# One-hot table reads of a DLRM tower on one core: tables loaded in 1 KB pieces, first-tile order written out, relative ids for the first two halves

### What is the reference?

```python
e = stack([tbl_f[ids[:, f]] for f in range(27)], axis=1)      # 2048 x 27 x 128
z = einsum("bnd,bmd->bnm", e, e), lower triangle without the diagonal   # 351 pairs
h = concatenate([z, dense_ctx], axis=1)                       # 351 + 16
h = maximum(h @ W_top1 + b_top1, 0)                           # 512
h = maximum(h @ W_top2 + b_top2, 0)                           # 256
y = h @ W_top3
```

### What was edited?

1. Tables are loaded two chunks (1 KB a partition) at a time for the first 112 partitions, and the last 13 partitions in one load: five loads for a table of 1,000 rows and six for one of 1,250, in place of two.
2. In the first tile the reads of the seven one-hot tables stand as 3, 2, 1, 1 and 0 ahead of the five quads, where they stood as 2, 1, 1, 1 and 2.
3. For the first 17 one-hot reads (of the first four tiles) ScalarE first turns the ids into floats, the partition's first row minus the id, in place. VectorE then compares them with a constant, where it compared integer ids with a number for each partition.
4. ScalarE makes the high part of a table after the copy of the read before, not ahead of the copy of the read.

```diff
--- before.py
+++ after.py
@@ -99,6 +99,10 @@
     assert all(tables[f].shape[0] == ROWS * c and c % GROUP == 0 for f, c in zip(ONE_HOT, CH))
     assert SLOTS >= LOOK * max(GROUPS)
     SPLIT = 112
+
+    PIECE = 2
+    LANDED = [16 * (c // PIECE + 1) for c in CH]
+    assert all(c % PIECE == 0 for c in CH)
     RAW = max(CH) * D
     RAWS = HT * TILE // 2 * (32 + FEATS) // RAW
 
@@ -152,7 +156,8 @@
         for q in range(QUADS):
             mine = hots[len(hots) * q // QUADS:len(hots) * (q + 1) // QUADS]
             if t == 0:
-                out += hots[len(hots) * (q + 1) // (QUADS + 1) if q else 0:len(hots) * (q + 2) // (QUADS + 1)]
+
+                out += hots[EARLIER[q - 1] if q else 0:EARLIER[q]]
             out.append(("quad", t, q))
             out += dots[q] if q < len(dots) else []
             out += after[q]
@@ -162,6 +167,8 @@
                     out.append(("ring", t - 1))
         return out
 
+    EARLIER = (3, 5, 6, 7, 7)
+    assert EARLIER[-1] == READ_IN_HALF[0] and len(EARLIER) == QUADS
     HOT0 = [("hot", 0, o) for o in hots_of(0)]
     END = [("dots", T - 1, 0), ("ring", T - 1), ("dots", T - 1, 1), ("layer2", T - 2), ("flat", T - 1),
            ("layer1", T - 1), ("layer2", T - 1)]
@@ -175,6 +182,8 @@
     for _, _, o in HOTS:
         BEFORE.append(BEFORE[-1] + GROUPS[o])
     READ = {step: n for n, step in enumerate(HOTS)}
+
+    RELATIVE = len(HOT0) + len(hots_of(1))
 
     EARLY = len(HOT0) + IDS
 
@@ -279,6 +288,7 @@
         staged = [sem(f"staged{o}") for o in range(O)]
         high_ready = sem("high_ready")
         low_ready = sem("low_ready")
+        ids_relative = sem("ids_relative")
         ids_loaded = [sem(f"ids_loaded{b}") for b in range(IDS)]
         hot_built = sem("hot_built")
         hot_used = sem("hot_used")
@@ -324,8 +334,10 @@
 
                     sp.wait_ge(low_ready, o)
                 rows = tables[ONE_HOT[o]].rearrange("(p c) d -> p (c d)", p=ROWS)
-                for a, b in ((0, SPLIT), (SPLIT, ROWS)):
-                    sp.dma_start(raw(o, a, b), rows[a:b, :]).then_inc(staged[o], 16)
+                for c in range(0, CH[o], PIECE):
+                    sp.dma_start(raw(o, 0, SPLIT)[:, c * D:(c + PIECE) * D],
+                                 rows[0:SPLIT, c * D:(c + PIECE) * D]).then_inc(staged[o], 16)
+                sp.dma_start(raw(o, SPLIT, ROWS), rows[SPLIT:ROWS, :]).then_inc(staged[o], 16)
 
             sp.dma_start(idx[:, 0, :], idx_rows[:, 0, :]).then_inc(idx_first, 16)
             for o in range(SHARED + 1):
@@ -393,7 +405,7 @@
                 out = bank_of(("hot", h, o))
                 whole = h == 0 and o >= WHOLE
                 if whole:
-                    pe.wait_ge(staged[o], 32)
+                    pe.wait_ge(staged[o], LANDED[o])
                 elif h == FIRST[o] or h == 1 and o >= WHOLE:
                     pe.wait_ge(low_ready, o + 1)
                 for i in range(GROUPS[o]):
@@ -527,16 +539,22 @@
             def build(n):
                 _, _, o = HOTS[n]
                 of = ids[0:ROWS, n % IDS, :]
-                dve.wait_ge(ids_loaded[n % IDS], 16 * (n // IDS + 1))
+                if n < RELATIVE:
+                    dve.wait_ge(ids_relative, n + 1)
+                else:
+                    dve.wait_ge(ids_loaded[n % IDS], 16 * (n // IDS + 1))
                 for i in range(GROUPS[o]):
                     k = BEFORE[n] + i
                     if k >= SLOTS:
                         dve.wait_ge(hot_used, k - SLOTS + 1)
                     for c in range(GROUP):
                         chunk = i * GROUP + c
-                        done = dve.tensor_scalar(one_hot[0:ROWS, k % SLOTS, c, :], of,
-                                                 row_of[0:ROWS, KINDS.index(CH[o]), chunk:chunk + 1], None,
-                                                 ALU.is_equal)
+                        columns = one_hot[0:ROWS, k % SLOTS, c, :]
+                        if n < RELATIVE:
+                            done = dve.tensor_scalar(columns, of.bitcast(F32), float(-chunk), None, ALU.is_equal)
+                        else:
+                            done = dve.tensor_scalar(columns, of, row_of[0:ROWS, KINDS.index(CH[o]), chunk:chunk + 1],
+                                                     None, ALU.is_equal)
                     done.then_inc(hot_built, 1)
 
             def place_dense(t):
@@ -618,9 +636,18 @@
         @block.scalar
         def _(act):
             def split_high(o):
-                act.wait_ge(staged[o], 32)
+                act.wait_ge(staged[o], LANDED[o])
                 act.copy(tbl[0:ROWS, 0, AT[o]:AT[o + 1], :],
                          raw(o, 0, ROWS).rearrange("p (c d) -> p c d", d=D)).then_inc(high_ready, 1)
+
+            def relative_ids(n):
+
+                act.wait_ge(ids_loaded[n % IDS], 16 * (n // IDS + 1))
+                if n == 0:
+                    act.wait_ge(rows_ready, len(KINDS))
+                kind = KINDS.index(CH[HOTS[n][2]])
+                act.activation(ids[0:ROWS, n % IDS, :].bitcast(F32), ids[0:ROWS, n % IDS, :], ACT.Identity,
+                               bias=row_of[0:ROWS, kind, 0:1], scale=-1.0).then_inc(ids_relative, 1)
 
             def copy_hot(h, o):
                 n = READ["hot", h, o]
@@ -677,19 +704,24 @@
                                    ACT.Relu).then_inc(h1_ready, 1)
 
             AHEAD = 3
+            LEAD = 2
             for o in range(AHEAD):
                 split_high(o)
+                relative_ids(o)
             for kind, *of in ORDER:
                 if kind == "hot":
                     n = READ["hot", of[0], of[1]]
-                    if n + AHEAD < WHOLE:
-                        split_high(n + AHEAD)
-                    elif n in SPLIT_AT:
-                        split_high(SPLIT_AT[n])
                 if kind == "quad":
                     copy_quad(*of)
                 elif kind == "hot":
                     copy_hot(*of)
+
+                    if AHEAD <= n + LEAD < WHOLE:
+                        split_high(n + LEAD)
+                    elif n + 1 in SPLIT_AT:
+                        split_high(SPLIT_AT[n + 1])
+                    if AHEAD <= n + LEAD < RELATIVE:
+                        relative_ids(n + LEAD)
                 elif kind == "ring":
                     copy_ring(*of)
                 elif kind == "flat":
```

### Where does the old version spend its time?

The page is one execution under the profiler, slowest core; times in us unless marked ns, Lnnn a source line. Parts: engine busy times, 40 slices in busy tenths (PEclk is TensorE's granted clock), DMA queues, the critical chain, the costliest instruction groups (busy, mean ns, idle before and its releaser), DMA issues.

```text
span 379.6 us, 9954 instructions
## 1 busy us (share of the span) xinstructions
PE 345.5 (91%) x4035; PEld 321.3 (85%) x4035; DVE 293.5 (77%) x821; ACT 153.5 (40%) x217; POOL 269.4 (71%) x287
## 2 busy tenths in 40 slices
PE   0787877699999999999999999999999999999985
PEld 0676766588999999998999999998999999998874
DVE  4985598598688968898689969798689869793432
ACT  3352554434343453434343453534243453533421
POOL 6777787777777777777777777777777777777400
PEclk9988999999999999999999999999999999999999
DMA  6994316963233333423333333324333343221100
GB/s 182 254 233 126 85 50 173 194 187 93 79 95 85 79 83 82 96 69 95 80 95 84 79 83 85 94 69 94 84 90 86 76 88 84 77 57 51 36 2 1
DMA packets 22988, 36.38 MB, mean 96 GB/s; under 512 B 6224, under 2 KB 17120, under 8 KB 22944
## 3 DMA queue, kind: packets, MB, share of 16 engines
q0 software_dynamic: 8896, 18.24, 19.9%
q1 hardware_dynamic: 14048, 17.52, 18.1%
HBM read 35.73 MB, written 0.01 MB: 94 GB/s over the span
## 4 chain that ended last, share of the span: by engine, by line
PE 75%; POOL 15%; issue 5%; DMA 2%; ACT 2%; DVE 1%; ACTq 0%; DVEq 0%
PE embT_ps L410 35%; PE gram_ps L442 13%; POOL emb L379 13%; PE h_ps L470 11%; PE h_ps L494 7%; PE embT_ps L420 6%; PE flat_ps L453 2%; DMA emb<-in_tbl,idx 2%; POOL flatT L379 2%; ACT embT L634 1%; DVE flat L568 1%; DMA idx<-in_idx_rows 0%; PE h_ps L481 0%; PE flat_ps L481 0%; DVE flat L569 0%
## 5 line engine op out<-in xcount | busy, mean ns | idle before, releaser
L379 POOL DMA_INDIRECT emb<-in_tbl,idx x272 | 262.7, 966 | 83.9 <-issue 81.8
L537 DVE TENSOR_SCALAR one_hot<-ids,row_of 125x256 fp32r<-125x256 int32 x658 | 204.6, 382 | 15.9 <-PE embT_ps L410 10.9
L410 PE MATMUL embT_ps<-one_hot,tbl 125*128 125x256 f32 x1284 | 180.5, 295 | 13.5 <-DVE one_hot L537 12.2
L410 PEld LDWEIGHTS embT_ps<-one_hot,tbl 125*128 125x128 f32 x1284 | 164.9, 193 | 19.1 <-issue 11.8
L634 ACT COPY embT<-embT_ps 128x256 f32<-128x256 f32 x77 | 48.2, 626 | 134.1 <-PE embT_ps L410 127.1
L642 ACT COPY embT<-embT_ps 128x512 f32<-128x512 f32 (+1 forms) x80 | 81.0, 1015 | 11.9 <-PE embT_ps L420 11.9
L568 DVE STREAM_TRANSPOSE flat<-gram_ps 128x864 f32<-128x864 f32 x31 | 33.5, 1082 | 42.7 <-PE gram_ps L442 41.1
L442 PEld LDWEIGHTS gram_ps<-embT 128*59 128x59 f32 x1984 | 56.2, 134 | 9.7 <-ACT embT L634 4.0
L442 PE MATMUL gram_ps<-embT 128*59 128x54 f32 x1984 | 60.3, 217 | 3.8 <-ACT embT L634 2.3
L420 PE MATMUL embT_ps<-ident,emb 128*128 128x128 f32 x272 | 43.4, 274 | 11.4 <-DMA emb<-in_tbl,idx 11.4
L420 PEld LDWEIGHTS embT_ps<-ident,emb 128*128 128x128 f32 x272 | 31.8, 141 | 13.5 <-DMA emb<-in_tbl,idx 12.8
(11 more groups left out here) (47 smaller groups left out, 86.7 us busy)
## 6 DMA issues: line engine op xcount, KB each, us to landing
ids<-in_ids_hot SPq DMA_DIRECT2D x77, 128.0 KB
emb<-in_tbl,idx POOLq DMA_INDIRECT x272, 3.1
embT<-in_tbl SPq DMA_DIRECT2D x5, 448.0 KB
w_sb<-in_tbl SPq DMA_DIRECT2D x3, 560.0 KB
w_sb<-in_W_ring SPq DMA_DIRECT2D x1, 756.0 KB
w_sb<-in_W_top SPq DMA_DIRECT2D x1, 512.0 KB
h1T<-in_tbl SPq DMA_DIRECT2D x1, 448.0 KB
w_sb<-in_tbl SPq DMA_DIRECT2D x1, 448.0 KB
```

Of the source, the lines that this page charges most:

```text
L379: pool.indirect_dma_start(gathered_row(t, s), None, tables[f][:, :], bass.IndirectOffsetOnAxis(ap=idx[:, t, f:f + 1], axis=0),).then_inc(g ...
L410: mm = pe.matmul(out[:, 0:HN], tbl[0:ROWS, part, AT[o] + chunk, :], one_hot[0:ROWS, k % SLOTS, c, :], start=(chunk == 0 and part == 0), st ...
L537: done = dve.tensor_scalar(one_hot[0:ROWS, k % SLOTS, c, :], of, row_of[0:ROWS, KINDS.index(CH[o]), chunk:chunk + 1], None, ALU.is_equal)
```

### How long did it take before?

| | before |
|---|---|
| median of 3 runs | 383.41 us (381.43 to 383.69) |
| the profiled execution | 381.41 us, span 379.6 us |
| PE busy | 345.5 us (91%) |
| DVE busy | 293.5 us (77%) |
| POOL busy | 269.4 us (71%) |
| ACT busy | 153.5 us (40%) |
| mean granted TensorE clock | 0.991 |
| chain that ended last | PE 75%, POOL 15%, issue 5%, DMA 2%, ACT 2%, DVE 1% |

### What was predicted before the run?

TensorE bounds most of the run, busy 218.44 of 220 us from 120 to 340 us. Gains of at most 1.7 us (0.70 wait, near 1.0 reads), counted as 1.1 us, gave 383.4 - 1.1 = 382.3 us, range 379.6 to 386.3 us.

### What happened to the run time?

The kernel now needs 1.1% more time.

| | before | after |
|---|---|---|
| median | 381.85 us (380.12 to 384.54, 10 runs) | 386.43 us (382.98 to 388.31, 10 runs) |
| ratio | | 1.0109, 95% interval 1.0068 to 1.0149 |
| profiled execution | 381.41 us, span 379.6 us | 386.20 us, span 384.4 us |
| PE / DVE / ACT / POOL busy | 345.5 / 293.5 / 153.5 / 269.4 us | 348.6 / 282.4 / 160.3 / 271.4 us |

What follows compares the result with a forecast made beforehand.

Steps and rivals of the forecast that it cites:

- Gathers come at GpSimd's own pace, so the change only alters how long TensorE idles: Up to 81 us, gathers issue about one each 1.25 us; earlier reads or tables change only TensorE's idling before 81.08 us.
- The sum: Whole run: 383.4 us less 1.1 us, counted from at most 1.7 us of gains, gives 382.3 us.
- The strongest way to a slower kernel: a third of 14 builds stretches a gather by 0.8 us, 4 us, 387.2 us: Before 81 us, constant compares might stretch gathers, adding 4 us; chance 0.13 for slower by over 1%.
- The weights' load starts 3 us sooner and crowds a gather less: 0.7 us back: Last table split about 3 us sooner, so the 75.77 us weight load crowds the 75.05 us gather less: 0.70 us.
- The two one-hot reads give back 0.46 + 0.51 us: Reads at 81.67 and 84.84 us fall from 3.10 and 3.15 to 2.64 us: near 1.0 us.
- The order of the first tile and the pieces: First tile's order: nothing should reach the end; smaller table loads move the same bytes.

### Why was the prediction wrong?

**The main cause.** TensorE waits for gathered rows up to about 80 us and is all but full from 90 to 340 us, so what is lost ahead of 90 us is lost for good. The change made GpSimd's gathers late in that part: the one that TensorE needs for the third quad of the third tile ended 2.86 us later, and landed later still. A gather that begins under an operation of VectorE on a whole table is held until 0.80 to 0.83 us behind the end of that operation, and more gathers met one. Two experiments show the weight of it. The kernel before with idle work on GpSimd and nothing else, so that the gather ended 1.7 us later, took 385.1 us against 382.2 (1.0076, interval 1.0042 to 1.0110). And with the subtraction (1.23 or 1.49 us) replaced by a shorter compare (0.75 or 0.89 us) the long gathers cost 1.4 us in place of 5.1, and the changed kernel fell from 386.4 to 382.8 us (ratio to the kernel before 1.0006, interval 0.9966 to 1.0046), while the same edit in the kernel before gave 0.9984 (0.9954 to 1.0013), nothing that can be told apart. How the whole loss divides between this, the landing of the gathers, the pieces and the clock stays open.

**Where the 4.8 us between the two profiled spans lie.** The third quad of the third tile is turned 3.76 us late (79.02 against 75.26 us): 2.86 us are the gather's end, 0.90 us are its landing (5.16 us after its end in place of 4.26 us). From that turn to the next quad's TensorE took 6.42 us in place of 5.82, of which 0.70 had been a wait: the dots alone took 2.95 in place of 1.94 us at a lower clock. From there to the first turn of the fourth tile it took 5.58 in place of 6.75 us, and 0.99 us of that are the two one-hot reads. 3.76 + 0.60 - 1.17 = 3.19 us. The remaining 1.6 us come in the last products, again at a lower clock (12 products in 2.77 us in place of 1.50). That last part isn't shown to be the change's: in two kernels with all but a piece of the change (the old order of the first tile; the last five tables split ahead of the copy) those 12 products took 1.50 us again.

**"Gathers come at GpSimd's own pace, so the change only alters how long TensorE idles."** This step failed. The frame was right (TensorE gated by gathers up to 81 us, nothing to win after it), but the pace was taken as given, and it is not. Over the first 52 gathers the long ones cost 3.2 us before and 5.1 us after, since the subtractions moved against the gathers (nine of ten held one, in place of five); and the new compare put 1.05 us of small stretches on top (15 gathers of 1.02 to 1.11 us in place of 2). The 1.9 us between the two traces are not a firm size: in five variants of the changed kernel that kept the subtractions and altered one other thing each, the long gathers cost 3.3 to 5.0 us. The sum also started from 383.4 us, the median of three executions, where that of ten is 381.85 us.

**"The strongest way to a slower kernel: a third of 14 builds stretches a gather by 0.8 us, 4 us, 387.2 us."** The place was right, and that the time came near (386.4 us; 4.6 us more than before, where 3.8 were said) is luck, as the mechanism was half wrong; the chance of 0.13 for slower by over 1% was small. The compare itself stretches a gather by 0.08 us, not 0.8. The long stretches belong to the subtractions, which were there before, and which had only to move. Taking the new compare out again even gave a slower kernel in the median, 388.6 us (1.0151, interval 1.0086 to 1.0217).

**"The weights' load starts 3 us sooner and crowds a gather less: 0.7 us back."** The first half came true (73.08 in place of 75.77 us), the second turned round. The fourth quad's wait of 0.70 us did go, but TensorE also came to that quad 4.4 us later (85.44 in place of 81.08 us). The load now stood ahead of the landing of the third quad's gather, and that one was the wait (2.64 us). In the changed kernel with integer ids put back it went out at 70.21 us, and the gather that ended at 71.00 us was turned only at 79.95 us. Holding the load back to 84 us took the kernel from 386.4 to 384.8 us (1.0065, interval 1.0038 to 1.0093, which overlaps that of the changed kernel), and in its trace the gather had also ended 1.6 us sooner; with the shorter operation in place of the subtraction as well it was 383.3 us, no better than with that alone. And with the last five tables split ahead of the copy the third quad waited 5.67 us, though the weights were asked for only after it (79.19 us). So the late landing is a second part of the delay, its size is open, and the weights are not its only cause.

**"The two one-hot reads give back 0.46 + 0.51 us."** Right: they fell from 3.10 and 3.15 us to 2.62 and 2.64 us. The term was right and was outweighed.

**The clock was missing from the sum.** In the trace of the kernel before, TensorE had 1.00 of the clock from 60 to 90 us, and in that of the changed one 0.73 up to 75 us and then 0.87. In the changed kernel it fell during a wait of 4.22 us (up to 60.15 us), was back at 1.00 from 66 to 72 us, and fell again around waits of 2.71 and 2.64 us (0.51 from 72 to 75 us, 0.65 from 78 to 81 us); the dots behind the last of them took 1.0 us more. In the kernel before the waits from 60 to 90 us were 2.3 us at most. The kernel with nothing but later gathers has 0.87 and 0.89, but its first fall (0.52 from 57 to 60 us) lies ahead of the first idle work on GpSimd (60.83 us) and can't come from it; the second (0.50 from 78 to 81 us) lies behind waits of 2.85 and 2.53 us, and its dots took 1.5 us more. That may be why 1.7 us of delay on GpSimd cost 2.9 us, but it isn't shown: by the interval the loss is 1.6 to 4.2 us, which holds 1.7 us too. The clock also differs between executions of one kernel, and the trace of the kernel before is one with a high clock, so how much of the 4.6 us is the clock's is open. The Trainium skill ("TensorE: Matmul & The Clock Gate", Part 1) tells of a gate that knows two levels only, 1.2 GHz for an idle array and 2.4 GHz; the granted clock of these stretches agrees (0.50 in the changed kernel from 60 to 63 us, 1.00 from 66 to 69 us), and values between are means of the two. What decides the moment of the fall is not shown here.

**The order of the first tile and the pieces.** With the old order the kernel took 387.3 us (1.0144, interval 1.0091 to 1.0198): as forecast, putting the new order in gained nothing that can be seen. The pieces had been put at nothing too, as they move the same bytes. With whole loads the kernel took 384.3 us (1.0039, interval 1.0000 to 1.0078), so they may have a part of some 2 us; whether, and by which way, is open, since the intervals touch and the trace is that of the longest of its ten executions. Open too is how the rest divides, because each edit moved the subtractions against the gathers anew, and in the traces that alone is worth up to 1.8 us.

### What carries over to other kernels?

Where one engine's stream is the pace of the whole (here the gathers up to 80 us), look in the trace for what stretches its instructions before you call its pace fixed, and ask what the change will move beside them. Less work on an engine that isn't the bottleneck (VectorE lost 11 us) buys little, and it shifts everything that stands beside the one that is. A large load that is started sooner isn't better: look at which small transfer it will stand ahead of.

### What did the hardware show that was not expected?

- In the traces of the two kernels a gather that started 0.04 to 1.12 us into a two-input VectorE operation on a whole table ended 0.80 to 0.83 us behind that operation's end (up to 2.26 us in place of 0.95); four that started 0.00 to 0.02 us into it were not held.
- An integer compare of one input over a whole table (0.75 to 0.89 us) held gathers too: one that started 0.41 us into it ended 0.81 us behind its end, one that started 0.33 us ahead of it 0.11 us behind its end.
- The compare of floats with a constant took 300 ns for 256 columns, the compare of integers with a number for each partition 383 ns; gathers beside the first took 1.02 to 1.03 us, beside the second mostly 0.94 to 0.95 us.
- A delay of 1.7 us on GpSimd cost 2.9 us in the median (by the interval 1.6 to 4.2 us). In its trace TensorE's clock was 0.50 from 78 to 81 us, where it had been 1.00 without the delay, and the dots took 3.45 in place of 1.94 us; a fall at 57 us came ahead of the delay.
